# Attention and experts layer: a down product stands behind the third gate step instead of the second

**Profile.** How to read it: one execution, slowest core, us unless ns; L and a number is a source line. 1 busy time by engine, 2 the same in 40 slices (tenths; PEclk the granted TensorE clock), 3 DMA queues, 4 the chain that set the end, 5 groups by cost and what they waited for, 6 DMA issues and landing times. The chain is left out here.

```text
span 2796.2 us, 59197 instructions
## 1 busy us (share of the span) xinstructions
PE 2417.3 (86%) x18056; PEld 1254.7 (45%) x18056; DVE 2027.9 (73%) x4449; ACT 1470.7 (53%) x1981; POOL 1032.1 (37%) x1295
## 2 busy tenths in 40 slices
PE   5729999999999999999999999997306999999991
PEld 2313343343343343343343343325305787888881
DVE  4539998998998998998998999944603555555554
ACT  3312666666666666676666666673102444444433
POOL 5524243242242342342342342433173333322274
PEclk9756999999999999999999999999657999999995
DMA  9999212011011011011011011002322222221154
GB/s 214 214 156 329 78 33 51 16 37 47 16 39 45 16 41 43 16 41 43 16 41 43 16 41 42 2 1 68 110 107 89 75 80 80 74 78 33 31 90 133
DMA packets 184093, 190.29 MB, mean 68 GB/s; under 512 B 37528, under 2 KB 165528, under 8 KB 183704
## 3 DMA queue, kind: packets, MB, share of 16 engines
q1 hardware_dynamic: 151240, 116.37, 17.8%
q0 software_dynamic: 15696, 41.02, 4.7%
q10 hardware_dynamic: 16896, 29.63, 3.6%
HBM read 115.65 MB, written 70.90 MB: 67 GB/s over the span
## 5 line engine op out<-in xcount | busy, mean ns | idle before, releaser
L766 DVE TENSOR_REDUCE part<-mx_ps 128x1 f32<-128x512 f32 (+1 forms) x2048 | 1239.6, 650 | 127.3 <-PE mx_ps L539 101.5
L710 ACT ACTIVATE prob<-sc_ps 128x1024 f32<-128x1024 f32 x1024 | 991.8, 1021 | 463.5 <-PE sc_ps L564 275.7
L539 PE MATMUL mx_ps<-kmax,qop 96*128 96x512 f16 (+3 forms) x2400 | 708.7, 348 | 53.7 <-DMA qop<-scratch_qs 49.3
L576 PE MATMUL acc<-prob,vals 128*32 128x512 f32 x4096 | 545.5, 605 | 6.0 <-POOL prob L837 6.0
L539 PEld LDWEIGHTS mx_ps<-kmax,qop 96*128 96x128 f16 x2400 | 209.1, 97 | 596.5 <-DVE part L766 331.2
L809 POOL TENSOR_SCALAR_AFFINE_SELECT prob<-prob 128x256 f32<-128x256 f32 x256 | 104.3, 407 | 1005.9 <-ACT prob L710 1005.9
L1369 PE MATMUL gu<-xh,half 128*128 128x256 f16 (+1 forms) x3744 | 400.0, 260 | 5.8 <-DVE xh L1472 5.8
L564 PE MATMUL sc_ps<-qop,kexp 97*128 97x512 f16 (+3 forms) x1280 | 360.3, 347 | 4.0 <-ACT joint L710 0.8
L1369 PEld LDWEIGHTS gu<-xh,half 128*128 128x128 f16 x3744 | 329.8, 98 | 47.8 <-issue 13.1
L1490 DVE SCALAR_TENSOR_TENSOR hid<-gu,ball,act_out 128x256 f32<-128x256 f32 (+1 forms) x312 | 140.0, 449 | 268.2 <-ACT act_out L1421 266.5
L561 PE MATMUL sc_ps<-qop,kexp 97*128 97x512 f16 (+3 forms) x1152 | 327.4, 347 | 4.1 <-ACT prob L710 3.3
(11 more groups left out here) (152 smaller groups left out, 2062.0 us busy)
## 6 DMA issues: line engine op xcount, KB each, us to landing
qop<-scratch_qs SPq DMA_DIRECT2D x480, 64.0 KB, 2.3
raw<-in_w ACTq DMA_DIRECT2D x16, 1024.0 KB, 10.5
scratch_xs<-zero POOLq DMA_DIRECT2D x23, 528.0 KB, 14.0
scratch_ys<-zero POOLq DMA_DIRECT2D x22, 512.0 KB, 34.5
xin<-scratch_xs SPq DMA_DIRECT2D x41, 256.0 KB, 2.8
scratch_qs<-stg SPq DMA_DIRECT2D x16, 512.0 KB, 7.2
scratch_vs<-vst SPq DMA_DIRECT2D x32, 256.0 KB, 8.4
raw<-in_wg ACTq DMA_DIRECT2D x8, 1024.0 KB, 5.1
```

Of the source, the lines that this page charges most:

```text
L539: last = nc.tensor.matmul(bank[:, col:col + width], q(cls), kmax[0:NSPLIT, h, run[0] * P:run[0] * P + width], start=True, stop=True, skip_ ...
L576: last = nc.tensor.matmul(acc[32 * h:32 * h + 32, :], vals[:, key_block(c, step), h, :], prob[:, (2 * step + h // 2) % NP, h % 2, :], star ...
L710: nc.scalar.activation(into, sc_ps[:, pair, :, :], ACT.Exp, scale=SCALE).then_inc(exped, 1)
L766: nc.vector.reduce_max(into, mx_ps[:, pos % NM, 0:width], AX).then_inc(slot_free, 1)
```

**Timings so far.**

| what | value |
|---|---|
| median of 3 runs | 2785.47 us |
| profiled execution, its own time | 2798.07 us |
| its span | 2796.2 us |
| TensorE matmul busy | 2417.3 us, 86% |
| VectorE busy | 2027.9 us, 73% |
| ScalarE busy | 1470.7 us, 53% |
| mean granted TensorE clock | 0.929 |
| gate steps' matmuls (L1369) | x3744, busy 400.0 us, idle before them 5.8 us |
| down products' matmuls (L1381) | x1632, busy 227.2 us, idle before them 34.2 us |
| gate steps' matmuls, first to last start | 2116.0 to 2733.7 us |
| down products' matmuls, first to last start | 2130.2 to 2735.6 us |
| TensorE matmul busy from 2200 to 2300 us | 94.49 us, granted clock 1.00 |

**Task.**

```python
B, S, D, F, E, K = (4, 512, 256, 1024, 8, 2)      # the x that comes in is (2, 2048, 256)
token_probs, probs_idx = top_k(softmax(x @ router_w.T), K)
def body(acc, params):
    y = gelu(einsum('bsd,fd->bsf', x, wgw) + wgb, approximate=False)
    h = y * (einsum('bsd,fd->bsf', x, w1w) + w1b)
    out = einsum('bsf,df->bsd', h, w2w) + w2b
    return (acc + out * g[..., None], None)
x = layernorm(x + ffn(x))
```

**Patch.** A constant BEHIND = 3 replaces the distance of 2: product f stands behind gate step f + 3, and three products instead of two stand behind the transposes.

```diff
+            BEHIND = 3
             pe.wait_ge(const_in, 64)
...
                 def multiply(blk, rows):
                     for f in range(FT):
                         gate_up(blk, f, e % 2, rows)
-                        if f >= 2:
-                            down_product(blk, f - 2, e % 2, rows)
+                        if f >= BEHIND:
+                            down_product(blk, f - BEHIND, e % 2, rows)
                     turn_x(blk + 1)
-                    down_product(blk, FT - 2, e % 2, rows)
-                    down_product(blk, FT - 1, e % 2, rows)
+                    for f in range(FT - BEHIND, FT):
+                        down_product(blk, f, e % 2, rows)
```

**Outcome.** New time over old: 0.9825, so faster.

| | kernel before | changed kernel |
|---|---|---|
| median of 4 runs | 2784.27 us (2782.7 to 2787.51) | 2735.88 us (2734.27 to 2737.87) |
| ratio, 95% interval | | 0.9825 [0.9808, 0.9842] |
| profiled execution, its own time | 2798.07 us | 2736.75 us |
| its span | 2796.2 us | 2734.9 us |

What follows compares the result with a forecast made beforehand. TensorE was taken to set the pace in the expert stage; 14.8, 9 and 1 us sum to 25, or 24 by the waits. Taking 23 us off 2785.5 gave 2762.5 us, between 2756 and 2772.

Steps and rivals of the forecast that it cites:

- what bounds the stage: Expert stage, 2116 to 2736 us: TensorE sets the pace, so a gain can come only from its idle time.
- which waits go: Expert stage: waits before product 0, before products 2 and 4 in half passes, and behind the transposes vanish.
- both waits vanish: 29 x 0.51 = 14.8 us: Full passes: waits of 0.18 us before product 0 and 0.33 us before product 6 go, saving 14.8 us.
- second sum: Expert stage: 31.4 us in 72 waits for hidden values, less the first pass's 7.6 us, gives 24 us.
- Half passes: 14.7 us, not 9: Half passes: waits of 1.17 us go, the next input's 0.46 us wait stays; 0.9 us net each, 9 us.
- the wait behind the transposes: End of a full pass: 0.33 us before product 6 goes, as product 5 then stands behind the transposes.
- The first pass: Start of the expert stage: its 7.6 us wait starts up the stage and may give 1 us back.
- The feared loss: Behind the last gate step: one product of 0.3 us a pass lies open, 12 us, 2797 us; slower 0.03.

**Why the prediction was wrong in size, and right in direction.**

**The main cause.** The kernel gains 48.4 us (2784.3 to 2735.9) because TensorE no longer waits for hidden values in the repeated passes (a full pass takes 256 rows, a half pass 128): passes 2 to 39, from VectorE's summing of the first pass to that of the last, take 546.6 us instead of 590.7, which is 44.2 us. With all waits for inputs and hidden values taken out of the old order, a full pass took 16.16 us, exactly as with the new order; with product 0 put back behind gate step 2 in the new order, which restores the first wait alone, it took 16.51. The granted clock was 1.00 (2.4 GHz) from 2200 to 2600 us before and after, so the clock has no part in the repeated passes.

**Right: what bounds the stage, and which waits go.** The prediction put the gain wholly into TensorE's idle time, named the waits before product 0, before products 2 and 4 in half passes, and behind the transposes, and said that they would vanish. They did; the group's idle time fell from 34.2 us to 0.0.

**Wrong: the price of a wait, the step "both waits vanish: 29 x 0.51 = 14.8 us".** It took the idle times that the profile prints, 0.18 us before product 0 and 0.33 us before product 6. A full pass in fact lost 0.94 us: 0.35, 0.50 and a third, unprinted wait of 0.09 us for the next input, which the prediction took for ready in full passes. The reason is in the rows: a matmul of 256 columns is drawn 273 ns long, but in a stream the next starts 109 ns after it (12 take 1.31 us). The last one's drawn end thus lies 0.16 us behind the moment at which the next could have started, and only what is left of the wait beyond that is printed as idle. Ahead of the second wait stand the four transposes, drawn 0.60 us long where the next matmul starts after 0.43 when nothing waits, a tail of 0.17 us. 0.18 + 0.16 and 0.33 + 0.17 are the 0.35 and 0.50 us measured. What was saved in a full pass in the plain case is 28 x 0.94 = 26.3 us where the printed times give 28 x 0.51 = 14.3. Putting the first wait back alone, with 0.18 us printed, cost 0.35 us in a full pass.

The prediction's second sum, 31.4 us of waits less 7.6, has the same fault and one more: the 31.4 us in 72 waits end at 2690 us, and the stage runs to 2736. Over the whole stage the printed waits for hidden values are 33.3 us in 79, 25.7 without the long one, and this too is far below 44.2.

The Trainium skill, "TensorE: Matmul & The Clock Gate", "Step-by-step: what each phase is for", says that the drain of one matmul overlaps the fill of the next, and that only an isolated one shows it. This trace agrees in the spacing, 109 ns from start to start where one matmul is drawn 273 ns long. The Trainium skill, "Perfetto Trace Analysis", "Tensor Engine Instruction (MATMUL, LD_WEIGHTS)", adds that TensorE's end times are estimates of the profiler; that is why the starts were used here.

**Missed: passes beside GpSimd's conversion of weights.** In the kernel before the first two passes of an expert took 17.82 + 17.28 us where the last expert's, with no conversion beside it, began with 17.37 + 17.10. VectorE's low half takes up to 0.92 us instead of 0.41 while GpSimd works, and TensorE waited for it, as here before product 0 (0.61 us printed for the usual 0.18):

```profile
2223.18 0.83 PE L1381 MATMUL ye_ps<-half,hh 128*128 128x256 f16 x6 [0.61 <-DVE hh L1495]
```

With GpSimd's first conversion put one pass later in the old order, so that it ran beside the second pass, that pass took 17.74 us instead of 17.10. The new order absorbs the delay: 16.68 + 16.00 us with conversion, 16.52 + 16.16 without. These passes add the remaining 3 of the 29.5 us that full passes gave. The prediction let one quiet pass stand for all.

**Half passes: 14.7 us, not 9.** The prediction counted the wait of 0.28 us behind the transposes among the gains, 1.17 us in all, and took about 0.3 off for the product moved behind the last gate step, which fills the wait for the next input. It is the other way round. The stretch from the last gate step to the next pass is fixed by the chain over the hidden values to the next input, 3.31 us before and after, and the 0.46 us wait for that input stayed. So the gain is all that leaves the stretch ahead of the last gate step: 0.61 us of the first wait, twice 0.22 us, and one whole product of 0.33 us, together 1.38 us; measured 1.39 to 1.58. One more product moved into that stretch, with a distance of 4, shortened half passes again by 0.33 to 0.54 us and left full ones at 16.16.

**Right for another reason: the wait behind the transposes.** The prediction said that it goes because product 5 then stands behind the transposes. With product 5 alone moved behind the transposes, at distance 2, nothing changed: ratio 0.9996, and the same wait one place further on. In the kernel before, product 6 starts 1.59 us behind the end of the last gate step, and product 5 and the transposes cover 1.08 us of that in either order. At distance 3 one more product (0.65 us) stands there, 1.73 us in all, and that is what removes the wait. With distance 3 and products 4 and 5 both ahead of the transposes it was gone too, but the next input came late and most full passes took 16.51 us.

**The first pass.** 1 us was reckoned. The two traces show 11.6 us, as VectorE's first low half took 7.87 us instead of 0.41 in the profiled execution of the kernel before, but most timed runs cannot have had it: with GpSimd's first conversion moved out of the way, the old order kept its time (0.9999 [0.9989, 1.0009]). Against old-order first passes without the long low half (19.74 us with that conversion moved, 20.31 with product 5 behind the transposes) the changed one (17.85 us) gains 1.9 to 2.5 us, and part of that may be chance: the other kernel with distance 3 in the loop, whose first pass has the same four gate steps at its start, took 7.77 us for them instead of 6.73, and 18.89 us for the pass. 44.2 + 2.5 = 46.7 us at most; the 1.7 us left to 48.4 are within the interval of the ratio, about 5 us to either side.

**The feared loss** of one product a pass lying open behind the summing (2797 us) did not come: in full passes the gate steps of the next pass follow the last product without a gap.

**What to carry to other kernels.**

Price a wait on TensorE by the distance between the starts on its two sides, less that distance where the same work runs without a wait; the printed idle time leaves out the last matmul's drawn tail, and a short wait can hide in it whole. In a software pipeline add up what work stands between a producer's trigger and its consumer: moving work across another item in that stretch changes nothing, adding to the stretch does, and where a fixed chain follows the last trigger, work moved behind that trigger is free as long as it fits into the chain's time and does not hold up the chain itself (here 3.31 us became 3.41 with one more product ahead of the transposes). Before multiplying one pass by their number, list the lengths of all passes and look at those that differ.

**What the runs showed of the hardware that was not expected.**

VectorE's subtraction with both inputs in SBUF (0.41 us alone) took 7.87 us in the kernel before and 6.99 us in the kernel with product 0 alone put back behind gate step 2, each time beside GpSimd's subtractions, and ended 0.29 us after the last of those; in the six other profiled executions the longest took 0.88 to 0.93 us. The Trainium skill, "SBUF — State Buffer", "Who interferes with whom", says that a VectorE instruction with two SBUF inputs contends with a GpSimd instruction that reads SBUF, and calls the port pair that the two engines share an exclusive lock. The usual delay, up to 0.5 us, agrees with that, as one GpSimd subtraction lasts 0.63 us (15.07 us for 24). The 7.87 us go beyond it: they span about a dozen GpSimd instructions. With GpSimd's conversion moved off the first pass, the first low half took 0.42 us. What decides between the usual delay and the long one stays open; no run here tried it.

TensorE's clock fell in the same stretch. Busy times of ten us each in the kernel before and in the changed one (granted clock in the third column from the end):

```profile
2120.00:2130.00 10.00, 2.67 (x19) 1.90 (x16) 8.16 (x2) 1.65 (x4) 9.82 (x16) 0.67 0.51 181
2130.00:2140.00 10.00, 9.77 (x69) 7.87 (x70) 3.28 (x9) 2.33 (x6) 0.00 (x0) 0.75 0.01 2
```

```profile
2120.00:2130.00 10.00, 10.00 (x94) 8.99 (x92) 6.19 (x14) 5.04 (x11) 5.39 (x8) 1.00 0.09 26
2130.00:2140.00 10.00, 10.00 (x94) 8.95 (x93) 4.67 (x12) 4.54 (x13) 0.00 (x0) 1.00 0.09 27
```

In stretches of 2 us the kernel before shows when it fell and rose:

```profile
2122.00:2124.00 2.00, 0.67 (x7) 0.36 (x4) 2.00 (x2) 0.97 (x3) 2.00 (x4) 1.00 1.08 358
2132.00:2134.00 2.00, 2.00 (x11) 1.42 (x10) 0.00 (x0) 0.00 (x0) 0.00 (x0) 0.50 0.04 8
```

The granted clock was 1.00 (2.4 GHz) from 2122 to 2124 us, where TensorE's gate steps ended, 0.50 (1.2 GHz) from 2126 to 2134, and 1.00 again from 2136. After 7.6 us without work TensorE thus began again at 1.2 GHz: the first product's 6 matmuls took 1.46 us where 0.82 is usual, the gate step behind it 2.77 instead of 1.47. By the starts, that product, the gate step and the next product took 2135.15 - 2130.23 = 4.92 us where 2.63 is usual. One long wait thus cost 2.3 us on top of its own length.
